# Causal attention: the maxima products of each unit issued ahead of its scores

**Profiler page.** The page is one execution under the profiler, slowest core; times in us unless marked ns, Lnnn a source line. Parts: engine busy times, 40 slices in busy tenths (PEclk is TensorE's granted clock), DMA queues, the critical chain, the costliest instruction groups (busy, mean ns, idle before and its releaser), DMA issues. The chain is left out here.

```text
span 9000.9 us, 110124 instructions
## 1 busy us (share of the span) xinstructions
PE 7561.4 (84%) x38804; PEld 3230.6 (36%) x38804; DVE 5682.7 (63%) x8970; ACT 4505.4 (50%) x5672; POOL 447.9 (5%) x941
## 2 busy tenths in 40 slices
PE   6666888898788889859977785978889799997999
PEld 4442222343422234436633342422224333342344
DVE  6755888443588854439954444678877676553455
ACT  6873777534277753343334333357773455433232
POOL 0000000000100000001100000010000111000000
PEclk7787999999799999969988897989999799998999
DMA  0001000110100011001111110220002100220023
GB/s 11 1 1 45 19 16 12 42 35 21 44 17 18 13 35 38 23 16 68 68 45 41 47 39 17 72 50 17 17 13 76 52 19 19 61 88 20 0 80 97
DMA packets 268713, 317.90 MB, mean 35 GB/s; under 512 B 114416, under 2 KB 149361, under 8 KB 266929
## 3 DMA queue, kind: packets, MB, share of 16 engines
q1 hardware_dynamic: 268208, 311.32, 11.4%
HBM read 279.97 MB, written 29.62 MB: 34 GB/s over the span
## 5 line engine op out<-in xcount | busy, mean ns | idle before, releaser
L1243 DVE TENSOR_REDUCE a_halves<-a_ring 128x1 f32<-128x512 f32 (+3 forms) x3840 | 2306.3, 655 | 398.6 <-PE a_ring L1082 308.4
L1227 ACT ACTIVATE a_prob<-a_s_ps 128x1024 f32<-128x1024 f32 (+3 forms) x1920 | 1811.0, 981 | 714.9 <-PE a_s_ps L1119 699.1
L1082 PE MATMUL a_ring<-a_ks,a_qs 51*128 51x512 bf16 (+3 forms) x3840 | 1085.2, 384 | 178.4 <-DVE a_halves L1243 172.6
L511 ACT ACTIVATE m_gated<-m_gate_ps,m_ba 128x512 f32<-128x512 f32 x896 | 615.3, 687 | 1186.3 <-PE m_gate_ps L444 1135.1
L464 PE MATMUL m_out_ps<-m_hid,m_wd 128*128 128x512 f32 x2048 | 1039.7, 596 | 0.0
L1135 PE MATMUL a_o_ps<-a_prob,v 128*9 128x512 f32 (+3 forms) x7680 | 974.7, 589 | 2.9 <-ACT a_prob L1227 1.4
L1119 PE MATMUL a_s_ps<-a_qs,a_ks 51*128 51x512 bf16 (+3 forms) x3840 | 740.4, 378 | 118.8 <-ACT a_qs L1205 56.6
L652 DVE TENSOR_TENSOR m_hid<-m_gated,m_wide 128x512 f32<-128x512 f32 x512 | 354.3, 692 | 497.8 <-PE m_out_ps L464 488.7
L639 DVE SCALAR_TENSOR_TENSOR m_hid<-m_up_ps,m_bb,m_gated 128x512 f32<-128x512 f32 x384 | 288.2, 751 | 481.3 <-PE m_up_ps L449 401.1
L1119 PEld LDWEIGHTS a_s_ps<-a_qs,a_ks 51*128 51x128 bf16 x3840 | 185.2, 93 | 1024.0 <-ACT a_prob L1227 639.5
L449 PE MATMUL m_up_ps<-xn,m_wb 128*128 128x512 f32 x1024 | 528.2, 597 | 26.9 <-DVE m_hid L639 26.9
(11 more groups left out here) (472 smaller groups left out, 9683.0 us busy)
## 6 DMA issues: line engine op xcount, KB each, us to landing
m_wide<-m_in_dram SPq DMA_DIRECT2D x768, 128.0 KB, 2.9
m_wide<-m_in_dram SPq DMA_DIRECT2D x256, 256.0 KB, 3.2
s_cn<-c_rows SPq DMA_DIRECT2D x64, 512.0 KB, 3.6
heads<-i_part SPq DMA_DIRECT2D x192, 128.0 KB, 1.7
a_qs<-heads SPq DMA_DIRECT2D x768, 32.0 KB
a_ks<-heads SPq DMA_DIRECT2D x768, 32.0 KB
m_wa<-in_L_ffn_W SPq DMA_DIRECT2D x2, 2048.0 KB
m_wd<-in_L_ffn_W SPq DMA_DIRECT2D x2, 2048.0 KB
```

Source lines behind the costliest of these rows:

```text
L511: nc.scalar.activation(gated[0:part, u % (2 if glu else HELD), :], gate_ps[0:part, u % 2, :], ACT.Silu if glu else ACT.Relu, bias=bias).th ...
L1082: mm = nc.tensor.matmul(ring[:, (use + i) % 3, 0:keys], qs[rows, g, pair, q * 128:(q + 1) * 128], ks[rows, g, pair, kh * TB:kh * TB + keys ...
L1227: nc.scalar.activation(prob[:, step % 4, 2 * pair:2 * pair + 2, off:TB], s_ps[:, use % 2, :, off:TB], ACT.Exp, scale=SCALE).then_inc(s.s_r ...
L1243: V.reduce_max(halves[:, q // 4, j * 4 + q % 4, kh:kh + 1], ring[:, use % 3, 0:keys], AX.X).then_inc(s.ring_read, 1)
```

**Timings so far.**

| | before |
|---|---|
| median of 3 runs | 9003.0 us (8995.31 to 9003.68) |
| profiled execution: its own time, span | 9002.61 us, 9000.9 us |
| PE (TensorE) busy | 7561.4 us, 84% |
| DVE (VectorE) busy | 5682.7 us, 63% |
| ACT (ScalarE) busy | 4505.4 us, 50% |
| causal attention: first and last mask product | 7070.9 us, 7705.6 us |

**Task.**

```python
dots = jnp.einsum('bhid,bhjd->bhij', q, k) * scale
causal = jnp.triu(jnp.ones((n, n), dtype=bool), k=1)
dots = jnp.where(causal, mask_value, dots)
attn = jax.nn.softmax(dots.astype(jnp.float32), axis=-1).astype(dots.dtype)
out = jnp.einsum('bhij,bhjd->bhid', attn, v)
out = out.transpose(0, 2, 1, 3).reshape(b, n, d)
return out @ Wo
```

**Modification.** In each unit of the causal attention the products for the maxima, with their masks, are issued ahead of the unit's scores. The other attentions keep scores first.

```diff
                 for n, (kt, pair) in enumerate(units(half)):
-                    scores(it, n)
+                    if not causal:
+                        scores(it, n)
                     for m in range(issued(it, n), issued(it, n + 1), TOGETHER):
                         maximum(m, m + tails(it, n), TOGETHER)
+                    if causal:
+                        scores(it, n)
                     if pair == 1 and kt % VALUES == 0:
                         for back in range(VALUES, 0, -1):
```

**Estimate beforehand.** TensorE's stream was taken to bound the causal attention. Gains of 8 + 7 + 1 less a loss of 4 gave 12 us, 0.13% of the kernel: predicted 8991 us, range 8974 to 9008.

**Outcome.** Slower: a run takes 0.67% more time than it did.

| | before | changed |
|---|---|---|
| median | 9003.3 us | 9064.5 us |
| single times | 8995.3 to 9005.0 | 9048.4 to 9070.4 |
| profiled execution: its own time, span | 9002.6, 9000.9 us | 9063.0, 9061.3 us |
| causal attention, first product (L1067) to last (L1161) | 667.3 us | 729.8 us |

The ratio is 1.0067, with a 95% interval of 1.0054 to 1.008: the change costs 61 us. The causal attention alone grew by 62.5 us in the trace.

The account below looks back on a forecast made before the run.

Parts of the forecast that it names:

- TensorE's stream bounds this stage: Causal attention, 7100 to 7700: TensorE busy 279.33 and 276.51 us of its 300 us halves; order matters only at standstills.
- 8 from maxima that fill the holes: Scores waiting for the copied maxima rows: some 0.55 us of product and mask fill each of 15 holes, about 8 us gained.
- 7 from scores that wait for exponentials: Scores' weight loads wait 27.0 us for the exponentials; a quarter to a third of it, 7 us, counted as gain.
- 1 from the sums: Previous step's sum products: a scores product now stands between them and the maxima they wait for, 1 us gained.
- The hole of 0.81 us: Timeline example: scores stand 0.81 us for the maxima rows, maxima start only then, though VectorE had run dry for 1.57 us.
- 4 us were taken off: Loss: ring waits of maxima now also hold back scores; turn products and values come nearer to their exponentials; 4 us.
- a way to the other side: Ring waits starve ScalarE, turn products and values wait half a microsecond in 32 steps: 9019 us; slower by over 0.2%, chance 0.13.

Follow-up runs that it names:

- kernel with thin stretches filled: Changed kernel with 13 extra scores products per pair of steps, results overwritten, put where TensorE waits for VectorE between narrow maxima; 8994.6 us, ratio 0.9985 to the kernel before.

**Why the prediction was wrong.**

The main cause of the loss is TensorE's granted clock. With the maxima ahead of the scores the causal attention runs for 228 us at 1.2 GHz, where it ran for 128 us before; the 100 us more are 40 to 45 of the 61 us lost, an estimate from stretches of both traces. What shows it is a kernel with the changed order in which 13 otherwise useless products for each pair of steps fill waits between narrow maxima: it stood at the lower clock for 63 us and took 8994.6 us, 70 us less than the changed kernel. The same 13 products put where TensorE hardly waits gave 289 us at the lower clock and 9089.9 us. The other 17 to 23 us are the order itself, at an unchanged clock. These alone would have put the kernel at 9020 to 9026 us, above the range that ended at 9008, so the clock is not the only thing that the prediction lacked. (In what follows the ring is the three PSUM banks that the maxima products go to, the turn products bring the next step's maxima into rows, sums, spread and project are products of the step before, and a pair is two steps, one first half and one second half.)

- The prediction took durations of products as fixed ("TensorE's stream bounds this stage; the order of its instructions matters only where it stands still"). The first half is right: TensorE is busy for 91 to 92% of the stage before and after. The second half is the step that failed. The sum has no term for the clock, though it had been 0.91 and 0.93 in the two halves that were read, and 16 values products take 1.69 us at the full clock and 3.57 us at the lower one. And even at the full clock the order matters where nothing waits: from spread to project to values the same products take 5.38 us in the old order and 5.81 us in the new one, with TensorE busy throughout.
- The gains were forecast at 16 us: 8 from maxima that fill the holes in front of scores which wait for the maxima rows, 7 from scores that wait for exponentials, 1 from the sums. The first two were hardly there to be had. They were read from rows of 27.0 and 11.3 us, which are waits of weight loads, and TensorE was still busy with other products in most of that time: from 7100 to 7700 the list of TensorE's own waits in front of scores has one entry, of 2.3 us. (In front of the sums it has 3.7 us before and none after.) The hole of 0.81 us that the prediction showed is one of 0.10 us on TensorE, whose values products ran until 7378.49. The rows are of the kernel before:

```profile
7376.80 1.69 PE L1135 MATMUL a_o_ps<-a_prob,v 128*9 128x512 f32 x16
...
7378.58 0.10 PEld L1119 LDWEIGHTS a_s_ps<-a_qs,a_ks 51*128 51x128 bf16 x2 [0.81 <-ACT a_qs L1205]
7378.59 0.23 PE L1119 MATMUL a_s_ps<-a_qs,a_ks 51*128 51x128 bf16 x2
...
PE a_s_ps L1119 <- ACT a_qs L1205: 2.3, 1, 2.3
```

- At the full clock the stretch with this hole got shorter by 0.10 us (4.76 to 4.66) and two others by 0.32 and 0.10 us (5.09 to 4.77, 4.35 to 4.25), 8 us in all for 16 pairs. But four more stretches without a turn got longer by 0.97 us together (3.88 to 4.23, 3.22 to 3.42, 1.73 to 1.97, 3.65 to 3.83), 16 us. So outside the turns the new order gains nothing, it loses 7 us.
- The loss was mis-sized: 4 us were taken off for turn products and values that come nearer to the exponentials and for ring waits ahead of the scores. The way from the project product to the first turn of a pair alone grew from 2.39 to 3.14 us, 12 us for 16 pairs. With scores first again in the unit of the turn and the one ahead of it this part came back: the kernel took 9051.1 us, and the stage at one clock, its length less 0.45 us for each microsecond at 1.2 GHz, fell from 627 to 616 us, against 610 before the change.
- The prediction named a way to the other side: waits for the ring starve ScalarE, so that turn products and values wait half a microsecond for exponentials in each of 32 steps, 9019 us. The turn products do wait, but once in a pair of steps, 10.6 us in 16 waits, and not by way of the ring, for which TensorE itself waits 35.8 us and waited 35.2 us before: the scores come 0.74 us later because two maxima products with masks stand ahead of them. That its time is close to what the order alone costs is in part luck.
- A rival would be that the reordering is all of the cost and the clock only goes along. Against it stand the two kernels with 13 extra products a pair: same order, as many products, and 113 us between their causal attentions at 0.95 and 0.81 of the clock (the second by its slowest run). And with the old order, but the scores issued twice in two units of each step, the time at the lower clock rose to 193 us and the kernel took 9032.8 us, with only 5 us more at one clock.

The Trainium skill, "TensorE: Matmul & The Clock Gate", in "A second HAM failure mode: psum-queue depth-cycling", tells of a kernel whose TensorE idles briefly between groups of matmuls as it cycles through PSUM banks, and whose clock goes back and forth between the levels for it. The trace agrees in so far as TensorE waits 0.2 to 0.7 us at a time for one of three banks and the clock falls behind many of these stretches. It does not fall behind all of them, and how busy TensorE was does not tell the one from the other. In the changed kernel the clock stayed up behind a stretch with 2.47 of 3.40 us busy, less than the 2.69 of 3.40 behind which it fell elsewhere (first two rows); in the kernel with filled waits it fell behind one with 3.22 of 3.40 us busy (last two rows):

```profile
7388.50:7391.90 3.40, 2.47 (x31) 1.10 (x29) 3.14 (x12) 2.43 (x3) 0.00 (x0) 1.00 0.02 5
7391.90:7395.30 3.40, 3.10 (x25) 1.17 (x27) 3.15 (x7) 2.81 (x3) 0.61 (x1) 1.00 0.01 2
...
7539.50:7542.90 3.40, 3.22 (x21) 1.42 (x21) 3.09 (x11) 1.50 (x4) 0.66 (x1) 1.00 0.27 77
7542.90:7549.70 6.80, 6.80 (x44) 2.40 (x42) 1.82 (x4) 3.89 (x5) 1.83 (x3) 0.50 0.30 80
```

What stays open: what decides where the clock falls. Before the change some pairs of steps had 3.4 us at the lower clock and some 10; with scores first again in the turn units every pair had about 14. Filled waits are one reading of the fast kernel; that its 13 products moved the rhythm of the steps to a lucky place is another, and one placement of each kind does not separate them. The kernel before with its own waits filled was not run either. Its pairs are 37.8 us at the full clock against 39.3, so if its clock could be held it should be faster than every kernel here; that is an estimate.

**What to carry to other kernels.**

Before a wait is counted as a gain, look at the engine and not at its weight loads: a wait of PEld of 0.81 us was 0.10 us on TensorE. Where the granted clock in a stretch bound by TensorE is under 1, part of the time is the clock's, and it is lost in the products at the lower clock, not in the waits ahead of them. It is worth a try to fill waits of a few tenths of a microsecond between small products with products whose results are thrown away, or better with useful ones; here 13 for each pair of steps took the clock of the steady part to 0.99 and 70 us off the changed kernel, while the same products elsewhere cost 25 us and doubled scores in the old order 30. And don't judge an order of instructions by its waits alone, or by one timing: compare stretches between the same two products at the same clock, and add a little work to see how much of a difference is the clock's.

**What was unexpected of the hardware.**

- Issuing the scores products twice in two units of each step, 0.3 to 0.4 us of work in each unit, moved the time at 1.2 GHz from 128 to 193 us without any change of order.
- The steps can lock into a rhythm: from the third pair on, all pairs of the kernel with scores first again in the turn units took 44.3 to 44.4 us with the clock at 0.85, while those of the kernel before took 39.2 to 42.4 us at 0.96 to 0.88.
- The kernel before itself took 8996.7 to 9023.6 us over 13 runs, with a mean granted clock of 0.918 in the first and 0.914 in the second of these, so its spread goes along with the clock.
- Only the levels 0.5 and 1 occur in the records of the clock. The Trainium skill, "TensorE: Matmul & The Clock Gate", section "What's actually happening", says the same of its gate, 1.2 GHz or 2.4 GHz and nothing between, and that the slow level is the default which activity lifts. The levels agree. As to the lift, 43 of the 63 us at the lower level in the kernel with thin stretches filled are at the start of the causal attention: TensorE had stood still for 22 us, was then busy for 38.4 of 43 us, and was at 1.2 GHz all that time before the clock rose.
